# Softmax exponentials taken in one instruction for eight heads, and projection weights converted in sixteen pieces instead of eight

## The chip, the cores and the metric

The kernel runs on the eight cores of one Trainium2 chip. All cores run the same program on their own 2048 tokens and read the same weights. The metric is the device time in microseconds of the slowest core. A core has five engines that each run their own instruction list in order: TensorE (PE, matmuls; PEld is its weight load), VectorE (DVE), ScalarE (ACT), GpSimd (POOL) and SyncE (SP, which here only issues transfers). ACT issues transfers too.

## The reference

The layer is a "macaron": a half-weighted feed-forward network (FFN), an attention, and the same FFN again, each on a layernorm of the residual x of shape 4 x 4096 x 1024. The FFN's weights are first quantized to -1, 0 and 1.

```python
def _quantize(W):
    gamma = jnp.mean(jnp.abs(W))
    return jnp.clip(jnp.round(W / (gamma + EPS)), -1.0, 1.0)
h   = relu(x @ quantize(W1).T + b1);  out = h @ quantize(W2).T + b2      # FFN
q, k, v = x @ Wq.T, x @ Wk.T, x @ Wv.T                                   # 16 heads of 64
scores  = q k^T / 8 + mask      # mask: same block of 64, or one of the 16 global tokens; causal
out     = softmax(scores) v @ Wo.T
x = x + 0.5 * FFN(layernorm(x));  x = x + ATTN(layernorm(x));  x = x + 0.5 * FFN(layernorm(x))
```

Each query sees at most 80 keys: its block of 64 and the 16 global ones.

## The kernel before

The program records its instructions through a small helper that keeps one list for each engine and adds the semaphore waits from named reads and writes. For every engine but PE that includes waits on the engine's own earlier instructions: an instruction that reads or writes a named buffer waits until the last writer of that name is done, and a transfer also waits until the last transfer on its own semaphore has landed. An engine's instructions, and the transfers that it issues, leave its list in order.

The order of the work is as follows. First comes the layernorm of the first 512 tokens and the quantization of W1 and W2 into DRAM scratch (`w1q_s`, `w2q_s`); the passes over W2 are mixed into the first FFN's first half (`ffn1`). While `ffn2` of that first tile runs on PE and DVE, ACT converts the four projection weights Wq, Wk, Wv and Wo from 32 to 16 bits: lines 930 to 951. Each of eight pieces is a load of 2 MB into `vaug32` (L938, both halves `w2stg0` and `w2stg1`), an ACT activation of 128x4096 into one of three 16-bit buffers (L942), and a store of 1 MB to scratch (L947). All three are in ACT's list. All stores are on one semaphore, `qkvs`. After the eight pieces an empty DVE instruction (L953) takes all the staging buffers back, and the next layernorm starts with the ACT copy of L211.

Then come four tiles of 512 tokens (`for t in range(NT)`), each with layernorm, FFN (the first tile's is done already), layernorm, projections (`proj`), attention (`attn`), layernorm and the second FFN.

Attention of a tile goes over eight half-steps k (four pairs of query blocks, two groups of eight heads). The halves alternate between the PSUM areas SA and SB and between halves of `esrc`, `psb`, `ptsb` and `negm`. A half-step is: scores by PE (L550, L558); the maximum over the 80 keys of each head by DVE (L578, into `negm`, negated); eight ACT exponentials, one for each head, which read 80 columns of PSUM with that head's maximum as bias (L583, into `psb`); the mask by POOL (L592); sums, reciprocal and cast by DVE (L597, L602, L606); the scaling by POOL (L612); the transposes by PE (L625) with their copy by ACT (L631); and the product with V by PE (L652) with its copy by ACT (L661). The loop issues them in the following order, so PE's list holds scores(k), the transposes of k-1 and the product of k-2, and DVE's list holds the maximum of k+1 behind the sums and the cast of k.

```python
for k in range(NH):
    scores_stage(k)
    smx_stage(k)
    if k >= 1: pt_stage(k - 1)
    if k >= 2: av_stage(k - 2)
```

The buffer `esrc` (f32, two halves of 8 x 80) is allocated and not used. After the eight half-steps come the output projection (L739) and its additions to the residual (L745).

Of the kernel before, what the change touches and what calls it, by code (L numbers as in the profile page):

```python
# [10 lines left out]
AF = mybir.ActivationFunctionType  # L11
ALU = mybir.AluOpType
AX = mybir.AxisListType

B, S, D = 4, 4096, 1024
# [82 lines left out]
def build_nc():  # L98
# [6 lines left out]
    wqt = nc.dram_tensor("wqt", [D, D], F32, kind="ExternalInput").ap()  # L105
    wkt = nc.dram_tensor("wkt", [D, D], F32, kind="ExternalInput").ap()
    wvt = nc.dram_tensor("wvt", [D, D], F32, kind="ExternalInput").ap()
    wot = nc.dram_tensor("wot", [D, D], F32, kind="ExternalInput").ap()
# [14 lines left out]
    wq_s = nc.dram_tensor("wq_s", [128 * NCH * D], BF16, kind="Internal").ap()  # L123
    wk_s = nc.dram_tensor("wk_s", [128 * NCH * D], BF16, kind="Internal").ap()
    wv_s = nc.dram_tensor("wv_s", [128 * NCH * D], BF16, kind="Internal").ap()
    wo_s = nc.dram_tensor("wo_s", [128 * NCH * D], BF16, kind="Internal").ap()

    with ExitStack() as st:
# [4 lines left out]
        h = E(nc.sbuf_tensor("h", [128, NFC * T], BF16))  # L133
# [5 lines left out]
        esrc = E(nc.sbuf_tensor("esrc", [128, 2 * 8 * 80], F32))  # L139
        psb = E(nc.sbuf_tensor("psb", [128, 2 * 8 * 80], BF16))  # L140
        ptsb = E(nc.sbuf_tensor("ptsb", [128, 2 * 8 * 128], BF16))
        negm = E(nc.sbuf_tensor("negm", [128, 16], F32))
# [48 lines left out]
        tmps3 = [xsq[:, 0:4096], xsq[:, 4096:8192], attnf[:, 0:4096]]  # L191
        TMPAL = [["xb"], ["sq"], ["attnf"]]
# [3 lines left out]
        em = Em()  # L196
# [339 lines left out]
        def attn(t, xr, xrname):  # L536
# [30 lines left out]
            def smx_stage(k):  # L567
                p, g = halves[k]
                hp = k % 2
                Sreg = SA if hp == 0 else SB  # L570
                sbanks = bk(2 * hp, 2 * hp + 1)
                nmv = negm[:, 8 * hp:8 * hp + 8]
                smv = sums[:, 8 * hp:8 * hp + 8]
                esv = esrc[:, 640 * hp:640 * hp + 640]
                psv = psb[:, 640 * hp:640 * hp + 640]
                s3d = Sreg[:].rearrange("p (h k) -> p h k", h=8)[:, :, 0:80]
                em.op("vector",
                      lambda e, s3d=s3d, nmv=nmv: e.tensor_reduce(  # L578
                          nmv, s3d, axis=AX.X, op=ALU.max, negate=True),
                      reads=sbanks, writes=[f"negm{hp}"])  # L580
                for hh in range(8):
                    em.op("scalar",
                          lambda e, hh=hh, psv=psv, Sreg=Sreg, nmv=nmv: e.activation(  # L583
                              psv[:, 80 * hh:80 * hh + 80],
                              Sreg[:, 128 * hh:128 * hh + 80], AF.Exp,
                              bias=nmv[:, hh:hh + 1]),
                          reads=sbanks + [f"negm{hp}"], writes=[f"psb{hp}"])
                mask = maskq0 if (t == 0 and p == 0) else maskstd
                mname = "maskq0" if (t == 0 and p == 0) else "maskstd"
                mb = mask[:].rearrange("p k -> p () k").broadcast_to([128, 8, 80])  # L590
                em.op("gpsimd",
                      lambda e, mb=mb, psv=psv: e.tensor_tensor(  # L592
                          psv.rearrange("p (h k) -> p h k", h=8),
                          psv.rearrange("p (h k) -> p h k", h=8), mb, ALU.mult),
                      reads=[f"psb{hp}", mname], writes=[f"psb{hp}"])
                em.op("vector",
                      lambda e, psv=psv, smv=smv: e.tensor_reduce(  # L597
                          smv, psv.rearrange("p (h k) -> p h k", h=8),
                          axis=AX.X, op=ALU.add),
                      reads=[f"psb{hp}"], writes=[f"sums{hp}"])  # L600
                em.op("vector",
                      lambda e, hp=hp, smv=smv: e.reciprocal(  # L602
                          rinvf[:, 8 * hp:8 * hp + 8], smv),
                      reads=[f"sums{hp}"], writes=[f"rinvf{hp}"])
                em.op("vector",
                      lambda e, hp=hp: e.tensor_copy(rinvb[:, 8 * hp:8 * hp + 8],  # L606
                                                     rinvf[:, 8 * hp:8 * hp + 8]),
                      reads=[f"rinvf{hp}"], writes=[f"rinvb{hp}"])
                rb = rinvb[:, 8 * hp:8 * hp + 8].rearrange(
                    "p h -> p h ()").broadcast_to([128, 8, 80])  # L610
                em.op("gpsimd",
                      lambda e, rb=rb, psv=psv: e.tensor_tensor(  # L612
                          psv.rearrange("p (h k) -> p h k", h=8),
                          psv.rearrange("p (h k) -> p h k", h=8), rb, ALU.mult),
                      reads=[f"psb{hp}", f"rinvb{hp}"], writes=[f"psb{hp}"])
# [109 lines left out]
            for half in range(2):  # L725
# [5 lines left out]
                      reads=["o_s"], writes=[f"pjb{half}"], sem=f"pjb{half}")  # L731
            for jc in range(NCH):
                half = jc // 4
                buf = pjb[half]
                pview, bank = p4view(jc)
                for c in range(NCH):
# [5 lines left out]
                          reads=[f"pjb{half}", "attnf"], writes=bank)  # L742
# [5 lines left out]
                      reads=bank + [f"xr_{rhalf}"], writes=[f"xr_{rhalf}"])  # L748

        def xload(t, hf):  # L750
# [20 lines left out]
              reads=["rowm"], writes=["b2rb"])  # L771
        em.op("scalar", lambda e: e.activation(b2rb[0:1, 512:1024], rows2[0:1, 0:512], AF.Copy),
              reads=["rows2"], writes=["b2rb"])
# [6 lines left out]
            writes=["xgres"], sem="xg")  # L780
        ln(xres[0], "xres0", True)

        for c in range(NCH):
            stg = wstage[c % 2]
            src = w1t[c * 128:(c + 1) * 128, :]
            dma(lambda e, stg=stg, src=src: e.dma_start(stg, src), writes=[f"wst{c % 2}"],
                sem=f"stg{c % 2}")
            em.op("vector",
                  lambda e, stg=stg, c=c: e.tensor_reduce(
                      gacc1[:, c:c + 1], stg, axis=AX.X, op=ALU.add,  # L790
                      apply_absolute_value=True),
                  reads=[f"wst{c % 2}"], writes=["gacc1"])
        em.op("tensor", lambda e: e.matmul(SA[0:1, 0:NCH], onescol[:], gacc1[:],
                                           start=True, stop=True),
              reads=["gacc1", "onescol"], writes=bk(0))
        em.op("vector", lambda e: e.tensor_reduce(growtot[0:1, 0:1], SA[0:1, 0:NCH],
                                                  axis=AX.X, op=ALU.add),
              reads=bk(0), writes=["growtot"])
        em.op("scalar", lambda e: e.activation(throw[0:1, 0:1], growtot[0:1, 0:1], AF.Copy,
                                               scale=0.5 / (D * DFF), bias=0.5 * QEPS),  # L800
              reads=["growtot"], writes=["throw"])
        em.op("scalar", lambda e: e.activation(nthrow[0:1, 0:1], growtot[0:1, 0:1], AF.Copy,
                                               scale=-0.5 / (D * DFF), bias=-0.5 * QEPS),
              reads=["growtot"], writes=["nthrow"])
        em.op("tensor", lambda e: e.matmul(SA[:, 0:1], onesrow[:], throw[0:1, 0:1],
                                           start=True, stop=True),
              reads=["throw", "onesrow"], writes=bk(0))
        em.op("tensor", lambda e: e.matmul(SA[:, 512:513], onesrow[:], nthrow[0:1, 0:1],
                                           start=True, stop=True),
              reads=["nthrow", "onesrow"], writes=bk(1))  # L810
        em.op("scalar", lambda e: e.copy(thrc[:, 0:1], SA[:, 0:1]), reads=bk(0),
              writes=["thrc"])
        em.op("scalar", lambda e: e.copy(nthrc[:, 0:1], SA[:, 512:513]), reads=bk(1),
              writes=["nthrc"])

        for c in range(NCH):
            stg = wstage[c % 2]
# [4 lines left out]
                reads=[f"w1q{c % 2}"], writes=[f"wst{c % 2}"], sem=f"stg{c % 2}")  # L822
            em.op("vector",
                  lambda e, stg=stg, ta=ta: e.tensor_scalar(
                      ta, stg, thrc[:, 0:1], None, ALU.is_gt),
                  reads=[f"wst{c % 2}", "thrc"], writes=[f"tmp{ia}"] + TMPAL[ia])
            em.op("vector",
                  lambda e, stg=stg, tb=tb: e.tensor_scalar(
                      tb, stg, nthrc[:, 0:1], None, ALU.is_lt),
                  reads=[f"wst{c % 2}", "nthrc"], writes=[f"tmp{ib}"] + TMPAL[ib])  # L830
# [9 lines left out]
                  sem="w1qs", batch=True)  # L840
# [86 lines left out]
        ffn2(xres[0], "xres0", True)  # L927


        qi = 0  # L930
        for name, win, wscr, scale in (("q", wqt, wq_s, 0.125), ("k", wkt, wk_s, 1.0),
                                       ("v", wvt, wv_s, 1.0), ("o", wot, wo_s, 1.0)):
            for half in range(2):
                srcw = bass.AP(win.tensor, (half * 4) * 128 * D,
                               [[D, 128], [128 * D, 4], [1, D]])
                isl = qi % 3
                slot = tmps3[isl]
                em.op("scalar", lambda e, srcw=srcw: e.dma_start(  # L938
                    vaug32[:].rearrange("p (c i) -> p c i", c=4), srcw),
                    writes=["w2stg0", "w2stg1"], sem="stg20")  # L940
                em.op("scalar",
                      lambda e, scale=scale, slot=slot: e.activation(  # L942
                          slot, vaug32[:], AF.Copy, scale=scale),
                      reads=["w2stg0", "w2stg1"],
                      writes=[f"tmp{isl}"] + TMPAL[isl])
                em.op("scalar",
                      lambda e, wscr=wscr, half=half, slot=slot: e.dma_start(  # L947
                          bass.AP(wscr.tensor, half * 4096, [[8192, 128], [1, 4096]]),
                          slot),
                      reads=[f"tmp{isl}"], writes=[f"{name}_s"], sem="qkvs")  # L950
                qi += 1

        em.op("vector", lambda e: e.engine_nop(),  # L953
              writes=["xb", "sq", "wst0", "wst1", "tmp0", "tmp1",
# [130 lines left out]
```

How the kernel before makes its waits and increments, by code:

```python
        def emit(engobj, ename):  # L996
            for fn, waits, inc, semname in em.ops[ename]:
                for (e2, v) in waits:
                    engobj.wait_ge(sems[e2], v)
                if fn is not None:
                    ins = fn(engobj)
                    if inc:
                        ins.then_inc(sems[semname], inc)
```

## Time and profile before

| | us |
|---|---|
| median of the two runs shown | 2333.28 |
| lowest and highest of them | 2302.39, 2364.17 |
| the profiled execution's time | 2301.49 |
| its span on the slowest core (core 5) | 2299.9 |
| spans of all cores | 2279.3 to 2299.9 |
| PE busy, share of the span | 1548.4, 67% |
| DVE busy | 522.9, 23% |
| ACT busy | 480.9, 21% |
| POOL busy | 84.8, 4% |
| DMA, mean rate | 129 GB/s |

The span goes from the first to the last instruction of the slowest core; 1.6 us of the execution's time lie around it. Busy shares are means over stages that differ: in the two FFNs and the projections PE works nearly all the time, while in the softmax and in the weight conversion it mostly waits. The chain of work that ended last follows the end of the program back to what released each step, so it tells which engine's time counts in which stage.

### The profile page before, as it was taken

The page shows a single profiled execution, that of the slowest core. Times are in us where ns is not written, and L with a number is a line of the kernel's source. Part 1 is how long each engine was busy: PE and PEld are TensorE (multiplying, and loading weights), DVE is VectorE, ACT ScalarE, POOL GpSimd, SP SyncE. Part 2 cuts the span into 40 slices and gives each one's busy share as a digit, 9 for nine tenths or more (in the row PEclk, how much of TensorE's full clock was granted, in tenths as well). Part 3 has the DMA queues.
Part 4 walks back from the last instruction along what each step waited for, and adds up shares of the span by engine and source line. Part 5 has one row for each costly group of instructions (what it writes and reads, how often), then busy time and mean ns, then how long its engine had stood idle before and what let it go on. Part 6 is the DMA issues. An engine that isn't in the chain of part 4 may idle for free.

```text
span 2299.9 us, 22842 instructions; the slowest of 8 cores (2279.3 to 2299.9 us)
## 1 busy us (share of the span) xinstructions
PE 1548.4 (67%) x8676; PEld 728.7 (32%) x8676; DVE 522.9 (23%) x714; ACT 480.9 (21%) x813; POOL 84.8 (4%) x68
## 2 busy tenths in 40 slices
PE   1003226834954795998837968979279789793698
PEld 0001102411533342443423423435234334353243
DVE  4653552002032202002223011021230020212300
ACT  1001002122223310303142203021522031124230
POOL 0000000000012000000030000000300000002000
PEclk7556657976965997998959989989579989895799
DMA  5777896871230244441301453412104534221044
GB/s 177 263 264 246 257 274 202 262 250 73 74 111 1 75 145 146 147 147 37 108 3 54 146 166 117 139 56 74 56 19 146 184 103 146 78 75 56 0 147 146
DMA packets 218498, 297.33 MB, mean 129 GB/s; under 512 B 6164, under 2 KB 194582, under 8 KB 215064
## 3 DMA queue, kind: packets, MB, share of 16 engines
q1 hardware_dynamic: 188056, 253.93, 35.1%
q10 hardware_dynamic: 30336, 41.95, 5.5%
q8 instruction: 71, 1.16, 0.2%
q14 instruction: 35, 0.29, 0.0%
HBM read 262.31 MB, written 33.55 MB: 129 GB/s over the span
## 4 chain that ended last, share of the span: by engine, by line
PE 55%; DMA 20%; DVE 9%; ACT 8%; issue 4%; POOL 2%; SPq 0%; ACTq 0%; DVEq 0%; POOLq 0%
PE PSB L386 16%; PE PSB L341 16%; PE PSB L458 10%; PE PSB L477 5%; ACT psb L583 4%; DMA w2q_s<-xsq 3%; PE PSB L739 3%; DMA w1b<-w1q_s 3%; DMA vaug<-w2t 2%; POOL psb L592 2%; ACT xsq L211 2%; PE SA L218 2%; DMA h<-w1t 2%; DMA xres<-xfm 1%; DMA w1q_s<-xsq 1%
## 5 line engine op out<-in xcount | busy, mean ns | idle before, releaser
L341 PE MATMUL PSB<-xhat,w1b 128*128 128x512 bf16 x2048 | 481.3, 397 | 149.2 <-DMA w1b<-w1q_s 120.6
L386 PE MATMUL PSB<-h,w2b 128*128 128x512 bf16 x2048 | 457.8, 381 | 16.6 <-DMA w2b<-w2q_s 14.5
L341 PEld LDWEIGHTS PSB<-xhat,w1b 128*128 128x128 bf16 x2048 | 203.6, 101 | 407.9 <-issue 192.9
L346 ACT ACTIVATE h<-PSB,b1s 128x512 bf16<-128x512 f32 x256 | 176.0, 687 | 530.0 <-PE PSB L341 300.2
L386 PEld LDWEIGHTS PSB<-h,w2b 128*128 128x128 bf16 x2048 | 196.0, 98 | 260.8 <-issue 36.4
L397 DVE SCALAR_TENSOR_TENSOR xres<-PSB,xres 128x512 f32<-128x512 f32 x64 | 44.2, 691 | 880.6 <-PE PSB L391 763.0
L458 PE MATMUL PSB<-xhat,pjb 128*64 128x512 bf16 x1024 | 230.9, 390 | 11.9 <-DVE xhat L263 11.9
L458 PEld LDWEIGHTS PSB<-xhat,pjb 128*64 128x64 bf16 x1024 | 115.0, 112 | 127.4 <-issue 24.6
L625 PE MATMUL PSB<-ident,psb 128*80 128x128 bf16 x256 | 33.5, 311 | 172.4 <-POOL psb L612 172.4
L218 PE MATMUL SA<-xsq,onesmean 128*1 128x512 bf16 x96 | 41.7, 613 | 159.3 <-ACT xsq L211 159.3
L211 ACT ACTIVATE xsq<-xres 128x4096 bf16<-128x4096 f32 x12 | 43.4, 3617 | 472.1 <-DMA xres<-xfm 222.2
L477 PE MATMUL PSB<-pjb,xhat 128*64 128x512 bf16 x512 | 112.9, 382 | 4.1 <-DVE vaug L484 4.1
L484 DVE CAST vaug<-PSB 64x512 bf16<-64x512 f32 x64 | 43.7, 683 | 293.9 <-PE PSB L477 290.5
L592 POOL TENSOR_TENSOR psb<-psb,maskstd 128x640 bf16<-128x640 bf16 x30 | 41.7, 1391 | 1323.1 <-ACT psb L583 1323.1
L625 PEld LDWEIGHTS PSB<-ident,psb 128*80 128x80 bf16 x256 | 27.1, 181 | 174.7 <-issue 174.7
L477 PEld LDWEIGHTS PSB<-pjb,xhat 128*64 128x64 bf16 x512 | 56.6, 111 | 59.7 <-issue 6.7
L583 ACT ACTIVATE psb<-SA,negm 128x80 bf16<-128x80 f32 x128 | 41.9, 328 | 134.0 <-PE SB L558 90.2
L218 PEld LDWEIGHTS SA<-xsq,onesmean 128*1 128x1 bf16 x96 | 10.4, 114 | 183.8 <-issue 183.5
L739 PE MATMUL PSB<-attnf,pjb 128*128 128x512 bf16 x256 | 63.7, 416 | 3.8 <-ACT attnf L661 3.8
L597 DVE TENSOR_REDUCE sums<-psb 128x8 f32<-128x640 bf16 x32 | 26.2, 820 | 161.8 <-POOL psb L592 161.8
L213 DVE TENSOR_TENSOR xsq<-xsq 128x4096 bf16<-128x4096 bf16 x12 | 27.5, 2292 | 149.6 <-ACT xsq L211 149.6
L463 ACT ACTIVATE q_hd<-PSB 64x512 bf16<-64x512 f32 x64 | 37.8, 591 | 100.2 <-PE PSB L458 100.2
(120 smaller groups left out, 952.4 us busy)
## 6 DMA issues: line engine op xcount, KB each, us to landing
w1b<-w1q_s SPq DMA_DIRECT2D x64, 1024.0 KB, 6.3
w2b<-w2q_s SPq DMA_DIRECT2D x64, 1024.0 KB, 6.5
h<-w1t SPq DMA_DIRECT2D x16, 2048.0 KB, 9.8
vaug<-w2t SPq DMA_DIRECT2D x32, 1024.0 KB, 6.8
pjb<-wk_s SPq DMA_DIRECT2D x10, 1024.0 KB, 5.8
xres<-xfm SPq DMA_DIRECT2D x8, 1024.0 KB, 8.0
pjb<-wq_s SPq DMA_DIRECT2D x8, 1024.0 KB, 10.9
pjb<-wv_s SPq DMA_DIRECT2D x8, 1024.0 KB, 5.8
```

Source lines behind the costliest of these rows:

```text
L211: em.op("scalar", lambda e: e.activation(xsq[:, 0:4096], xr[:], AF.Copy), reads=["xr_lo", "xr_hi"], writes=["xb"])
L218: lambda e, c=c: e.matmul(SA[0:1, 0:T], onesmean[:], xsq[:, c * T:(c + 1) * T], start=(c == 0), stop=(c == NCH - 1)),
L341: lambda e, lhs=lhs, c=c, pview=pview: e.matmul(pview, lhs, xhat[:, c * T:(c + 1) * T], start=(c == 0), stop=(c == NCH - 1)),
L346: lambda e, j=j, pview=pview: e.activation(h[:, j * T:(j + 1) * T], pview, AF.Relu, bias=b1s[:, j:j + 1]),
L386: lambda e, buf=buf, c2=c2, pview=pview: e.matmul(pview, buf[:, c2 * 128:(c2 + 1) * 128], h[:, c2 * T:(c2 + 1) * T], start=(c2 == 0), stop ...
L397: lambda e, k=k, pview=pview: e.scalar_tensor_tensor(xr[:, k * T:(k + 1) * T], pview, 0.5, xr[:, k * T:(k + 1) * T], ALU.mult, ALU.add),
L458: lambda e, lhs=lhs, c=c, pview=pview: e.matmul(pview, lhs, xhat[:, c * T:(c + 1) * T], start=(c == 0), stop=(c == NCH - 1)),
L477: lambda e, buf=buf, c=c, blk=blk, pview=pview: e.matmul(pview[0:64, :], xhat[:, c * T + blk * 64:c * T + blk * 64 + 64], buf[:, c * 512:( ...
L583: lambda e, hh=hh, psv=psv, Sreg=Sreg, nmv=nmv: e.activation(psv[:, 80 * hh:80 * hh + 80], Sreg[:, 128 * hh:128 * hh + 80], AF.Exp, bias=n ...
L592: lambda e, mb=mb, psv=psv: e.tensor_tensor(psv.rearrange("p (h k) -> p h k", h=8), psv.rearrange("p (h k) -> p h k", h=8), mb, ALU.mult),
L625: lambda e, hh=hh, ph=ph, psv=psv: e.transpose(PSB2_bf[0:80, ph * 1024 + 128 * hh: ph * 1024 + 128 * hh + 128], psv[:, 80 * hh:80 * hh + 8 ...
L739: lambda e, lhs=lhs, c=c, pview=pview: e.matmul(pview, lhs, attnf[:, c * T:(c + 1) * T], start=(c == 0), stop=(c == NCH - 1)),
```

## The change

There are two edits. In `smx_stage` the eight ACT exponentials with a bias are replaced by one DVE addition and one ACT exponential. The DVE instruction adds the negated maximum, broadcast over the 80 keys, to the scores of all eight heads, reading PSUM and writing `esrc` in SBUF as f32; the ACT instruction takes the exponential of all 640 columns of `esrc`. Which instructions read the PSUM scores changes with it: now DVE alone.

In the conversion of the projection weights, eight pieces of 2 MB become sixteen of 1 MB. A piece is loaded into one half of `vaug32`, alternately, each half with a name and a semaphore of its own; the activation has 128x2048; the store has 512 KB and stays on `qkvs`. In ACT's list the order is load, activation, store for each piece, as it was.

```diff
--- before.py
+++ after.py
@@ -578,13 +578,14 @@
                       lambda e, s3d=s3d, nmv=nmv: e.tensor_reduce(
                           nmv, s3d, axis=AX.X, op=ALU.max, negate=True),
                       reads=sbanks, writes=[f"negm{hp}"])
-                for hh in range(8):
-                    em.op("scalar",
-                          lambda e, hh=hh, psv=psv, Sreg=Sreg, nmv=nmv: e.activation(
-                              psv[:, 80 * hh:80 * hh + 80],
-                              Sreg[:, 128 * hh:128 * hh + 80], AF.Exp,
-                              bias=nmv[:, hh:hh + 1]),
-                          reads=sbanks + [f"negm{hp}"], writes=[f"psb{hp}"])
+                nb = nmv.rearrange("p h -> p h ()").broadcast_to([128, 8, 80])
+                em.op("vector",
+                      lambda e, s3d=s3d, nb=nb, esv=esv: e.tensor_tensor(
+                          esv.rearrange("p (h k) -> p h k", h=8), s3d, nb, ALU.add),
+                      reads=sbanks + [f"negm{hp}"], writes=[f"esrc{hp}"])
+                em.op("scalar",
+                      lambda e, psv=psv, esv=esv: e.activation(psv, esv, AF.Exp),
+                      reads=[f"esrc{hp}"], writes=[f"psb{hp}"])
                 mask = maskq0 if (t == 0 and p == 0) else maskstd
                 mname = "maskq0" if (t == 0 and p == 0) else "maskstd"
                 mb = mask[:].rearrange("p k -> p () k").broadcast_to([128, 8, 80])
@@ -927,28 +928,27 @@
         ffn2(xres[0], "xres0", True)
 
 
-        qi = 0
-        for name, win, wscr, scale in (("q", wqt, wq_s, 0.125), ("k", wkt, wk_s, 1.0),
-                                       ("v", wvt, wv_s, 1.0), ("o", wot, wo_s, 1.0)):
-            for half in range(2):
-                srcw = bass.AP(win.tensor, (half * 4) * 128 * D,
-                               [[D, 128], [128 * D, 4], [1, D]])
-                isl = qi % 3
-                slot = tmps3[isl]
-                em.op("scalar", lambda e, srcw=srcw: e.dma_start(
-                    vaug32[:].rearrange("p (c i) -> p c i", c=4), srcw),
-                    writes=["w2stg0", "w2stg1"], sem="stg20")
-                em.op("scalar",
-                      lambda e, scale=scale, slot=slot: e.activation(
-                          slot, vaug32[:], AF.Copy, scale=scale),
-                      reads=["w2stg0", "w2stg1"],
-                      writes=[f"tmp{isl}"] + TMPAL[isl])
-                em.op("scalar",
-                      lambda e, wscr=wscr, half=half, slot=slot: e.dma_start(
-                          bass.AP(wscr.tensor, half * 4096, [[8192, 128], [1, 4096]]),
-                          slot),
-                      reads=[f"tmp{isl}"], writes=[f"{name}_s"], sem="qkvs")
-                qi += 1
+        for qi in range(16):
+            name, win, wscr, scale = [("q", wqt, wq_s, 0.125), ("k", wkt, wk_s, 1.0),
+                                      ("v", wvt, wv_s, 1.0), ("o", wot, wo_s, 1.0)][qi // 4]
+            qr = qi % 4
+            stg = vstg[qi % 2]
+            isl = qi % 3
+            outb = tmps3[isl][:, 0:2048]
+            srcw = bass.AP(win.tensor, (qr * 2) * 128 * D,
+                           [[D, 128], [128 * D, 2], [1, D]])
+            em.op("scalar", lambda e, stg=stg, srcw=srcw: e.dma_start(
+                stg.rearrange("p (c i) -> p c i", c=2), srcw),
+                writes=[f"w2stg{qi % 2}"], sem=f"stg2{qi % 2}")
+            em.op("scalar",
+                  lambda e, scale=scale, stg=stg, outb=outb: e.activation(
+                      outb, stg, AF.Copy, scale=scale),
+                  reads=[f"w2stg{qi % 2}"], writes=[f"tmp{isl}"] + TMPAL[isl])
+            em.op("scalar",
+                  lambda e, wscr=wscr, qr=qr, outb=outb: e.dma_start(
+                      bass.AP(wscr.tensor, qr * 2048, [[8192, 128], [1, 2048]]),
+                      outb),
+                  reads=[f"tmp{isl}"], writes=[f"{name}_s"], sem="qkvs")
 
         em.op("vector", lambda e: e.engine_nop(),
               writes=["xb", "sq", "wst0", "wst1", "tmp0", "tmp1",
```

## Rows read from the trace of the kernel before

**Rows 1.** The page's chain that ended last: shares by engine, then by line

```profile
PE 55%; DMA 20%; DVE 9%; ACT 8%; issue 4%; POOL 2%; SPq 0%; ACTq 0%; DVEq 0%; POOLq 0%
PE PSB L386 16%; PE PSB L341 16%; PE PSB L458 10%; PE PSB L477 5%; ACT psb L583 4%; DMA w2q_s<-xsq 3%; PE PSB L739 3%; DMA w1b<-w1q_s 3%; DMA vaug<-w2t 2%; POOL psb L592 2%; ACT xsq L211 2%; PE SA L218 2%; DMA h<-w1t 2%; DMA xres<-xfm 1%; DMA w1q_s<-xsq 1%
```

**Rows 2.** Timeline of one softmax step, third tile (start us, duration us, what)

```profile
1624.92 0.82 DVE L578 TENSOR_REDUCE negm<-SA 128x8 f32<-128x640 f32 x1
1625.06 1.25 POOL L612 TENSOR_TENSOR psb<-psb,rinvb 128x640 bf16<-128x640 bf16 x1 [1.65 <-DVE rinvb L606]
1625.84 3.27 ACT L583 ACTIVATE psb<-SA,negm 128x80 bf16<-128x80 f32 x8 [3.06 <-DVE negm L578]
...
1628.82 0.20 PE L558 MATMUL SB<-kg_hd,q_hd 64*64 64x16 bf16 x2
1629.00 1.00 ACT L631 COPY ptsb<-PSB 80x1024 bf16<-80x1024 bf16 x1
1629.25 1.39 POOL L592 TENSOR_TENSOR psb<-psb,maskstd 128x640 bf16<-128x640 bf16 x1 [2.94 <-ACT psb L583]
1630.74 0.82 DVE L597 TENSOR_REDUCE sums<-psb 128x8 f32<-128x640 bf16 x1 [5.00 <-POOL psb L592]
...
1632.14 0.82 DVE L578 TENSOR_REDUCE negm<-SB 128x8 f32<-128x640 f32 x1
```

**Rows 3.** Single lines: count, ns min/median/max, first and last start, shapes

```profile
L583 ACT ACTIVATE psb<-SA,negm x128: 327/328/329, 670.7 to 2125.7; 128x80 bf16<-128x80 f32 x128
...
L578 DVE TENSOR_REDUCE negm<-SA x16: 823/824/825, 669.8 to 2121.8; 128x8 f32<-128x640 f32 x16
...
L397 DVE SCALAR_TENSOR_TENSOR xres<-PSB,xres x64: 690/692/692, 410.0 to 2294.7; 128x512 f32<-128x512 f32 x64
...
L213 DVE TENSOR_TENSOR xsq<-xsq x12: 2291/2292/2293, 20.3 to 2162.5; 128x4096 bf16<-128x4096 bf16 x12
...
L243 ACT ACTIVATE rowrb<-rowr x12: 629/630/630, 28.1 to 2170.8; 1x512 bf16<-1x512 f32 x12
...
L211 ACT ACTIVATE xsq<-xres x12: 3617/3617/3617, 16.5 to 2158.8; 128x4096 bf16<-128x4096 f32 x12
```

**Rows 4.** Chain that ended last, 400 to 560 us (start us, us, what)

```profile
by line: DMA vaug<-wvt 17.1%; DMA vaug<-wkt 16.3%; DMA vaug<-wqt 14.9%; ACT xsq L942 13.6%; DMA vaug<-wot 12.2%; ACT attnf L942 4.5%; issue 3.2%; DMA wo_s<-xsq 2.4%; ACT xsq L211 2.3%; PE SA L218 2.2%; DVE xhat L263 1.6%; PE SA L224 1.5%; A
...
402.68 10.31 DMA vaug<-wqt
...
413.12 3.63 ACT xsq L942
416.81 0.34 ACTq L947
417.18 13.59 DMA vaug<-wqt
...
518.93 9.54 DMA vaug<-wot
...
532.25 3.90 DMA wo_s<-xsq
...
536.49 3.63 ACT xsq L211
```

**Rows 5.** Timeline: last instruction of the first FFN (start us, us, what)

```profile
485.77 0.17 DVE L417 SCALAR_TENSOR_TENSOR xgres<-SA,xgres 128x16 f32<-128x16 f32 x1 [0.52 <-PE SA L412]
```

**Rows 6.** DMA rate, 486 to 536 us in 40 slices of 1.25 us

```profile
GB/s 3 0 0 111 413 269 180 354 403 410 344 33 0 0 0 229 400 210 341 410 429 426 79 0 0 0 138 387 275 265 423 416 419 193 0 0 0 184 419 236
```

**Rows 7.** Transfers of 1 MB (L850) and 512 KB (L912): issues, then time to landing

```profile
L850 SPq DMA_DIRECT2D vaug<-w2t x16: 367/368/3070, 191.7 to 262.4; - x16
...
DMA to landing us min/median/max: 4.8/6.4/13.1
...
L912 ACTq DMA_DIRECT2D w2q_s<-xsq x11: 366/366/366, 278.3 to 375.1; - x11
...
DMA to landing us min/median/max: 3.2/5.5/12.2
```

## The prediction

> **What bounds the kernel now.** I read the chain that ended last first, by engine and by line: PE holds 55% of it, DMA 20%, and the lines of the change show as ACT L583 with 4% and, spread over small entries, the loads of the weight conversion [rows 1]. So the two edits touch two stretches of the path, and each has to be priced from its own stretch.
>
> The softmax stretch I read in the timeline of one half-step [rows 2]. The maximum starts at 1624.92, the exponentials at 1625.84, the mask at 1629.25, the sums at 1630.74, the next maximum at 1632.14: a step of 7.22 us in which one engine works at a time. The next maximum starts where the cast behind the sums ends, because it stands behind it in DVE's list; its scores have long been there (the last matmul on SB ends at 1629.02). So every microsecond between maximum and mask is on the path. The step occurs 32 times: 16 maxima on SA [rows 3] and as many on SB.
>
> The conversion stretch I read in the chain from 400 to 560 us [rows 4]. It goes load, activation, store, load, without a break, from 402.68 until the layernorm's copy at 536.49. The FFN beside it ended at 485.94 [rows 5], 50 us earlier. So this stretch is on the path too, from its first load to its last store, and the loads alone are 60.5% of the 160 us shown, 96.8 us.
>
> **Edit one, the softmax.** Removed: from the exponentials' start to the mask's start 3.41 us, of which 3.27 are eight activations and 0.14 the hand-over to POOL [rows 2]. One activation takes 327 ns [rows 3], eight would be 2.62; the pitch is (3.27 - 0.33)/7 = 0.42 us, since each writes the same name and waits for the one before.
>
> Added on ACT: one activation of 640 columns, f32 from SBUF, without a bias from a buffer. Two such rows are L243 with 512 columns, 630 ns, and L211 with 4096, 3617 ns [rows 3]: 0.833 ns a column, so 0.630 + 128 x 0.000833 = 0.74 us. High end 0.80: the bias form takes 327 ns for 80 columns where this line gives 270, 0.06 more. Low end 0.68: the copy L631, 1.00 us for 1024 columns [rows 2], less 384 x 0.000833.
>
> Added on DVE: the addition, PSUM and SBUF in, f32 out, 128x640. The trace has none of this shape. Nearest are L578, which reads the same PSUM view, 824 ns, and L397, PSUM and SBUF in and f32 out, 692 ns for 512 columns, which at the same rate is 0.865 for 640 [rows 3]. I take 0.83. The low end is a bf16 product of SBUF operands, L213, 2292 ns for 4096, 0.56 ns a column: 0.36 + 0.15 = 0.51. The high end is 0.83 plus a wait for POOL: the scaling of the step before runs from 1625.06 to 1626.31, and the addition would start at 1625.84, so up to 0.47 more, 1.30. The hand-over from DVE to the next instruction is 0.10 (0.92 - 0.82) [rows 2].
>
> So a step changes by 3.41 - (0.83 + 0.10) - (0.74 + 0.14) = 1.60 us less, 7.22 to 5.62; ends 3.41 - 0.61 - 0.82 = 1.98 and 3.41 - 1.40 - 0.94 = 1.07. The next thing that could be late is PE: scores for the step after end 4.10 us after a maximum starts (1629.02 - 1624.92) and would be wanted at 5.62, so 1.5 us of cover stay. Behind the exponential in ACT's list stand the copies L631 and L661, 1.00 and 0.59 us; with 0.74 that is 2.3 of 5.62, so the transposes' copy and the product with V behind it aren't late either. The new wait, addition for maximum, holds up only the sums, which need its result anyway. Over 32 steps: 32 x 1.60 = 51.2 us less, ends 63.4 and 34.2.
>
> **Edit two, the conversion.** It gives each half of the staging buffer its own name, but the list of ACT stays load, activation, store. A store waits for its activation, and the next load stands behind that store. In the trace the load at 417.18 follows the store at 416.81 [rows 4], 0.37 us later, in list order. So load i+1 isn't issued before activation i is done, two buffers or one; nothing overlaps that did not before, and every piece pays its fixed parts.
>
> Activations: 8 x 3.62 become 16 of 2048 columns, 0.630 + 1536 x 0.000833 = 1.91 us. From its end to the store 0.07 and from there to the load 0.37 [rows 4]. Before, 8 x (3.62 + 0.44) = 32.5; after, 16 x (1.91 + 0.44) = 37.6: 5.1 more.
>
> Loads: the same bytes, but eight fixed parts more. How large one is, I read in the last cycle, where no other queue moves bytes. Store issue at 518.56, load issue at 518.93, landing 9.54 later at 528.47 [rows 4]. The rate in slices of 1.25 us [rows 6] is 138, 387, 275, 265, 423, 416, 419, 193 from 518.50 on: traffic from about 519.3 to 527.8, 8.5 us for the store's 1 MB and the load's 2 MB. The two ends without traffic, 0.7 and 0.6, are 1.4 us that a half-size piece keeps, while 8.5 halve. So eight more cost 8 x 1.4 = 11.2 us. Low end 0, if pieces halved exactly. High end 2.5: a 512 KB store lands in 3.2 us at best [rows 7] against 3.90 for 1 MB [rows 4], so 0.7 is what half the bytes save and 2.5 stays; 20 us. The 1.4 makes a load of 1 MB behind its small store take about 5.3 us, between the quickest 1 MB load, 4.8, and the median, 6.4 [rows 7]. The Trainium skill (DMA: Bandwidth & Descriptors, Anatomy of one DMA) gives about 2.0 us fixed for a DMA whatever its size, measured on another issuing path, which is more than the 1.4 seen here: by it the eight would cost 16.0 and the whole sum would be 2270.7.
>
> The last store is half as large: 3.90 to 3.2, 0.7 less. Sum of edit two: 5.1 + 11.2 - 0.7 = 15.6 us more; ends 4.4 and 24.4.
>
> **Sum.** 2301.5 - 51.2 + 15.6 = 2265.9, so 2266 us, 1.5% under the profiled execution's 2301.49. That execution lies 31.8 us under the median of the two runs shown, 2333.28, and close to the lower of them; the forecast is for executions like it.
>
> **The rivals.**
> (a) DVE and POOL get in each other's way: the addition reads SBUF while POOL's scaling still runs. Then 0.47 us in the 28 steps that have a scaling before them, 13.2 us: 2279. For it: no row shows DVE reading SBUF beside POOL. Against it: the scaling takes 1.25 us beside the maximum, the mask 1.39 alone [rows 2], so overlap as such costs nothing. The Trainium skill (SBUF — State Buffer, Who interferes with whom) lets a DVE instruction collide with GpSimd only with two SBUF inputs or in its two-port modes; this one has one input in PSUM; no run here shows it yet.
> (b) Pieces halve exactly, with no fixed part: 2301.5 - 51.2 + 4.4 = 2255, just over 2% faster. Against it stand the slices without traffic [rows 6].
> (c) The change does in edit two what the two buffers suggest: loads run ahead of activations. Then the stretch falls to its loads, 96.8 us and a last piece of about 2.4 and 3.2, from 133.8 in all (536.49 - 402.68), some 31 less: 2301.5 - 51.2 - 31 = 2219. Against it stands the list order.
> (d) Slower than before: the 16 stores share one semaphore, so a store waits in ACT's list until the last one has landed, and the next load behind it. It begins to decide when a 512 KB store takes longer than a piece's cycle, 5.3 + 2.35 = 7.7 us, and wipes out the gain at (133.8 + 51.2)/16 = 11.6 us a piece. Small stores landed in 3.2 to 12.2 us, median 5.5 [rows 7]; were all at 12.2 with 0.4 for issuing, the stretch would be 16 x 12.6 = 202 us, 68 more: 2301.5 - 51.2 + 68 = 2318. The median speaks against it.
>
> **How the numbers follow.** The forecast's mechanism 0.72, (a) 0.12, (b) 0.08, (c) 0.03, (d) 0.05. The likeliest one's own range is 2252 to 2282. The bounds of both edits together give 2301.5 - 63.4 + 4.4 = 2243 and 2301.5 - 34.2 + 24.4 = 2292. The range for 8 in 10 reaches from 2242 to 2300, a little past these since the runs shown lie above the profiled one. Faster by over 2% (about what a measurement of this kernel can tell from no change) means under 2255.5: (c), most of (b) and the low edge of the first, 0.18. Slower by over 2% needs more than (d): 0.02. Within 2%: 0.80.
>
> **What would show it.** In the changed kernel's softmax timeline: maximum 0.82, addition 0.83, exponential 0.74, and a step of 5.62 us; a wait of the addition until the scaling's end would be (a). In the conversion: sixteen loads, each issued after a store, a landing of about 5.3 us once the FFN has ended, a cycle of 7.7, and the layernorm's copy some 15 us later than before; a load that is issued before an activation ends would be (c), a store that idles for the one before it (d). The forecast is wrong if PE's scores end after the maximum is free to start, or if the addition takes much over 0.9 us.

## The result and the profile after

| | before | after |
|---|---|---|
| median, us | 2319.17 (10 runs) | 2277.33 (11 runs) |
| ratio, 95% interval | | 0.990 (0.987 to 0.993) |
| profiled execution, us | 2301.49 | 2273.98 |
| spans of the cores, us | 2279.3 to 2299.9 | 2249.9 to 2272.4 |

Some executions of any of these kernels run some per cent longer, at a lower granted clock (0.76 to 0.80 in one of the changed kernel, 0.81 to 0.82 in the others); the ratios leave them out and the medians don't, so the two medians lie further apart than the ratio says. The changed kernel is 1% faster. The forecast was 2266, 35.6 us under the profiled execution of before; the profiled executions lie 27.5 apart.

The first edit did what the sum said. The timeline of one softmax step of the changed kernel, third tile (start us, duration us, engine, line, what):

```profile
1622.35 0.82 DVE L578 TENSOR_REDUCE negm<-SA 128x8 f32<-128x640 f32 x1
1622.56 1.25 POOL L613 TENSOR_TENSOR psb<-psb,rinvb 128x640 bf16<-128x640 bf16 x1 [1.65 <-DVE rinvb L607]
1623.28 0.82 DVE L583 TENSOR_TENSOR esrc<-SA,negm 128x640 f32<-128x640 f32 x1
...
1624.20 0.74 ACT L587 ACTIVATE psb<-esrc 128x640 bf16<-128x640 f32 x1 [3.64 <-DVE esrc L583]
...
1625.08 1.39 POOL L593 TENSOR_TENSOR psb<-psb,maskstd 128x640 bf16<-128x640 bf16 x1 [1.26 <-ACT psb L587]
...
1626.34 0.20 PE L558 MATMUL SB<-kg_hd,q_hd 64*64 64x16 bf16 x2
1626.57 0.82 DVE L598 TENSOR_REDUCE sums<-psb 128x8 f32<-128x640 bf16 x1 [2.47 <-POOL psb L593]
...
1627.91 0.82 DVE L578 TENSOR_REDUCE negm<-SB 128x8 f32<-128x640 f32 x1
```

Against [rows 2]: the maximum starts at 1622.35, the addition (L583) at 1623.28, the one exponential (L587) at 1624.20, the mask (L593) at 1625.08, the next maximum at 1627.91. A step is 5.56 us where it was 7.22, and the forecast had 5.62. The last scores for the next step end at 1626.54, 1.37 us before they are wanted, so PE isn't late. The two new instructions, with count, ns min/median/max, first and last start (the first line is of SA alone, 16 of the 32 steps):

```profile
L583 DVE TENSOR_TENSOR esrc<-SA,negm x16: 824/825/826, 702.2 to 2099.6; 128x640 f32<-128x640 f32 x16
...
L587 ACT ACTIVATE psb<-esrc x32: 736/737/738, 703.1 to 2106.0; 128x640 bf16<-128x640 f32 x32
```

The second edit cost more than the sum said. The chain that ended last, conversion stretch of the changed kernel's slowest core (start us, us, what):

```profile
403.01 6.75 DMA vaug<-wqt
...
522.65 0.34 ACTq L948
...
523.02 5.67 DMA vaug<-wvt
...
528.77 1.92 ACT attnf L944
...
530.75 0.34 ACTq L948
...
531.12 5.67 DMA vaug<-wot
...
556.69 6.01 DMA vaug<-wot
...
564.77 2.65 DMA wo_s<-xsq
...
567.83 3.63 ACT xsq L211
```

It holds sixteen loads, from 403.01 to the layernorm's copy at 567.83, 164.8 us; before it was 133.8 [rows 4]. A quiet cycle (one with no other queue's transfers beside it), from the store issue at 522.65 to that at 530.75, is 8.10 us: a load of 5.67, an activation of 1.92, issues. The other quiet loads take up to 6.34. The forecast had 5.3 for the load and 7.7 for the cycle. The rate of the core's transfers from 522.5 to 566.5 us, in slices of 1.1 us:

```profile
GB/s 48 376 246 320 413 26 0 0 287 287 335 372 149 0 0 164 313 287 320 339 7 0 0 164 320 264 320 354 7 0 0 220 290 223 328 346 22 0 0 343
```

A piece moves for about five slices at a mean near 315 GB/s, where the large pieces had 370 [rows 6] (3.15 MB in 8.5 us): 1.57 MB, the load's and the store's together, take about 5.0 us (4.6 to 5.3 in the five whole pieces shown) and not the 4.25 that half of 8.5 would be.

Since each core has its own stretch, the table has it for all: from the start of the conversion's first load to the start of the layernorm's copy (L211) behind it. A row is one execution of its kernel, and rows with the same conversion lie up to 3.8 us apart (160.8 and 157.0). Where no ratio stands, the kernel ran once.

| kernel | stretch, mean of 8 cores | lowest to highest | ratio of time to before (95%) |
|---|---|---|---|
| before | 132.2 | 129.7 to 134.8 | |
| after | 160.8 | 155.8 to 165.2 | 0.990 (0.987 to 0.993) |
| e1_softmax_only | 132.6 | 130.2 to 135.7 | 0.973 (0.965 to 0.981) |
| e11_softmax_timed, the same again | 131.2 | 128.4 to 134.3 | 0.977 (0.974 to 0.980) |
| e2_pieces_only | 157.0 | 153.3 to 160.3 | 1.013 (1.008 to 1.017) |
| e5_late8 | 118.2 | 117.1 to 120.4 | |
| e6_late16 | 145.1 | 142.5 to 150.2 | |
| e7_8stores | 142.3 | 136.9 to 149.0 | |
| e8_8loads | 141.3 | 137.1 to 144.5 | |
| e4_swap | 130.5 | 127.5 to 135.4 | |
| e9_swap_timed, the same again | 129.7 | 127.2 to 133.1 | 0.975 (0.972 to 0.977) |
| e3_load_ahead | 120.5 | 117.4 to 123.8 | 0.969 (0.963 to 0.975) |
| e10_ahead_timed, the same again | 121.9 | 116.1 to 127.5 | 0.972 (0.969 to 0.974) |

### The profile page after: what moved, and what is told of

The parts are those of the page before. It is cut to its first block, busy times and chain, and to the rows that moved or that the text cites. A ratio compares the mean times of both kernels' runs of the same rounds, so it can differ in the third digit from the quotient of the medians.

```text
span 2272.4 us, 22495 instructions; the slowest of 8 cores (2249.9 to 2272.4 us)
## 1 busy us (share of the span) xinstructions
PE 1546.9 (68%) x8676; PEld 728.5 (32%) x8676; DVE 547.7 (24%) x746; ACT 425.2 (19%) x597; POOL 84.8 (4%) x68
## 4 chain that ended last, share of the span: by engine, by line
PE 57%; DMA 21%; DVE 10%; ACT 6%; issue 3%; POOL 2%; SPq 0%; ACTq 0%; DVEq 0%; POOLq 0%
PE PSB L386 17%; PE PSB L341 17%; PE PSB L458 10%; PE PSB L477 5%; DMA w2q_s<-xsq 3%; PE PSB L740 3%; DMA vaug<-w2t 3%; DMA w1b<-w1q_s 2%; POOL psb L593 2%; ACT xsq L211 2%; PE SA L218 2%; DMA vaug<-wkt 2%; DMA vaug<-wqt 2%; DMA w1q_s<-xsq 1%; DMA xres<-xfm 1%
## 5 line engine op out<-in xcount | busy, mean ns | idle before, releaser
L386 PEld LDWEIGHTS PSB<-h,w2b 128*128 128x128 bf16 x2048 | 196.2, 98 | 254.8 <-issue 30.8
L211 ACT ACTIVATE xsq<-xres 128x4096 bf16<-128x4096 f32 x12 | 43.4, 3617 | 468.5 <-DMA xres<-xfm 219.9
L593 POOL TENSOR_TENSOR psb<-psb,maskstd 128x640 bf16<-128x640 bf16 x30 | 41.7, 1391 | 1268.4 <-ACT psb L587 1268.4
L213 DVE TENSOR_TENSOR xsq<-xsq 128x4096 bf16<-128x4096 bf16 x12 | 27.5, 2292 | 183.0 <-ACT xsq L211 183.0
L355 PE MATMUL SA<-xghat,w1b 128*128 128x16 bf16 x256 | 11.4, 171 | 71.9 <-ACT hg L360 71.9
L587 ACT ACTIVATE psb<-esrc 128x640 bf16<-128x640 f32 x32 | 23.6, 737 | 191.6 <-DVE esrc L583 191.6
## 6 DMA issues: line engine op xcount, KB each, us to landing
pjb<-wq_s SPq DMA_DIRECT2D x8, 1024.0 KB, 10.6
```

Source lines behind the costliest of these rows:

```text
L211: em.op("scalar", lambda e: e.activation(xsq[:, 0:4096], xr[:], AF.Copy), reads=["xr_lo", "xr_hi"], writes=["xb"])
L386: lambda e, buf=buf, c2=c2, pview=pview: e.matmul(pview, buf[:, c2 * 128:(c2 + 1) * 128], h[:, c2 * T:(c2 + 1) * T], start=(c2 == 0), stop ...
L593: lambda e, mb=mb, psv=psv: e.tensor_tensor(psv.rearrange("p (h k) -> p h k", h=8), psv.rearrange("p (h k) -> p h k", h=8), mb, ALU.mult),
```

## The experiments

**The two edits apart.** The first kernel keeps the new softmax and takes the old conversion; the cut is against the changed kernel, as are all below.

```diff
-        for qi in range(16):
...
+        for name, win, wscr, scale in (("q", wqt, wq_s, 0.125), ("k", wkt, wk_s, 1.0),
+                                       ("v", wvt, wv_s, 1.0), ("o", wot, wo_s, 1.0)):
+            for half in range(2):
...
```

> Edit one alone, the conversion stays at eight pieces of 2 MB. Theory (the softmax gained what was forecast, the conversion lost about twice what was forecast): the softmax step stays at 5.55 us as in the changed kernel, 32 x 1.67 = 53 us less, so about 2247 us and a ratio of 0.977 to before; the conversion stretch stays at 130 to 134 us. Rival (part of the softmax gain is given back elsewhere, and the conversion cost little): 2262 to 2272 us, a ratio above 0.983.

Measured: a median of 2244.28 us, a ratio of 0.973 in the first and 0.977 in the second set of runs, so about 61 and 53 us less. From the first maximum to the output projection's first matmul the four tiles take 63.4 + 64.4 + 63.1 + 63.8 = 254.8 us before and 49.9 + 50.6 + 50.3 + 49.9 = 200.7 after. The 54.1 us between them are the whole gain of this edit as far as the ratios tell; none of it is seen to be given back later. The rival, which had it below 39 us, falls.

The second kernel is the other half: the old softmax and sixteen pieces.

```diff
-                      lambda e, psv=psv, esv=esv: e.activation(psv, esv, AF.Exp),
...
+                for hh in range(8):
...
```

> Edit two alone, the softmax stays at eight exponentials. Theory: the conversion stretch of the slowest core grows from about 133 to about 164 us as in the changed kernel, nothing behind it gives that back, so about 2330 us and a ratio of 1.010 to 1.014. Rival (it costs what the prediction's sum said, 15.6 us): 2317 us, a ratio of 1.007 or less.

Measured: a median of 2325.58 us, a ratio of 1.013, 29 us more, with the lower end of the interval at 19, so the rival's 15.6 falls. The stretch grew by 24.8 us as a mean over the cores and by 28.7 in the changed kernel. So the edits add up to within a few us, and the question is what in the stretch costs about twice the forecast's 15.6.

**Is it the FFN's loads beside it?** Two kernels with the new softmax whose conversion waits until the first FFN's last addition to the residual, one with eight pieces and one with sixteen. Their time isn't compared, since the cover is given up.

```diff
             em.op("scalar", lambda e, stg=stg, srcw=srcw: e.dma_start(
                 stg.rearrange("p (c i) -> p c i", c=2), srcw),
-                writes=[f"w2stg{qi % 2}"], sem=f"stg2{qi % 2}")
+                reads=["xr_hi"], writes=[f"w2stg{qi % 2}"], sem=f"stg2{qi % 2}")
```

That is the one with sixteen pieces; the other has the same word in the load of the eight.

> Edit one, and eight pieces of 2 MB whose first load waits until the first FFN has added its last result, so that no other queue moves bytes beside the conversion. This kernel is for the stretch, not for its time. From the quiet cycles of the kernel before, 13.6 to 14.6 us, eight make 109 to 117 us. To be set against the same with sixteen pieces.

> Both edits, sixteen pieces of 1 MB whose first load waits until the first FFN has added its last result. From the quiet cycles of the changed kernel, 8.0 to 8.8 us, sixteen make 128 to 140 us, 20 to 25 more than eight large ones. Theory (most of the loss is a fixed part of each piece, which the prediction put too low): the difference to eight pieces is 20 to 25 us of the 31 lost. Rival (the loss comes from the FFN's loads beside it): the difference is the forecast's 15 us or less, and the rest goes with the FFN's loads.

The chain that ended last, core 7, of e5_late8 (start us, us, what), from its first load to its last store:

```profile
476.02 7.76 DMA vaug<-wqt
...
487.98 9.58 DMA vaug<-wqt
...
501.69 12.80 DMA vaug<-wkt
...
575.53 9.59 DMA vaug<-wot
...
588.89 3.89 DMA wo_s<-xsq
```

And of e6_late16, also core 7:

```profile
467.32 4.76 DMA vaug<-wqt
...
474.62 5.93 DMA vaug<-wqt
...
593.09 6.33 DMA vaug<-wot
...
601.86 6.01 DMA vaug<-wot
...
609.95 2.65 DMA wo_s<-xsq
```

The stretches are 118.2 and 145.1 us, a little longer than was expected of both since the projection's first loads still fall into them (beside those a load of e5 takes 12.80). Their difference is 26.9, against 28.7 with the FFN beside it. So the FFN's loads have next to no part in the loss, and the rival falls. The lines also give the prices free of other queues' transfers. The first load of each has no store ahead of it: 7.76 us for 2 MB, 4.76 for 1 MB (the lowest of the eight cores; the medians are 8.05 and 4.89). A straight line through the two has 3.0 us for a megabyte and 1.8 whatever the size. With the store of the piece before issued 0.37 us ahead, the 2 MB take 9.58 and the 1 MB about 6.0 (5.93, 6.33 and 6.01 shown): the large store adds 1.8, the one of half the size 1.2. Two small loads with their stores take 12.0 where a large one takes 9.6: 2.4 us for each extra piece, 1.8 from the load's own fixed part and 0.6 from the store's, as far as two sizes of each can tell.

**Loads or stores?** One kernel keeps sixteen loads and activations and stores every two pieces at once; another keeps sixteen activations and stores and loads two pieces at once. Both have the new softmax.

```diff
...
-                      bass.AP(wscr.tensor, qr * 2048, [[8192, 128], [1, 2048]]),
-                      outb),
...
+            if qi % 2 == 1:
...
+                          bass.AP(wscr.tensor, qr * 4096, [[8192, 128], [1, 4096]]),
+                          slot),
...
```

> Both edits, sixteen loads of 1 MB and sixteen activations, but one store of 1 MB for every two pieces. It tells whether the fixed part is the loads' or the stores'. If the loads': eight store issues of 0.37 us go, 3 us, and the stretch stays at 158 to 163 us. If half of it is the stores': the loads without a store ahead of them land in about 4.8 us, and the stretch falls to 145 to 152 us.

```diff
...
-                           [[D, 128], [128 * D, 2], [1, D]])
...
+            if qi % 2 == 0:
+                srcw = bass.AP(win.tensor, (qr * 2) * 128 * D,
+                               [[D, 128], [128 * D, 4], [1, D]])
+                em.op("scalar", lambda e, srcw=srcw: e.dma_start(
+                    vaug32[:].rearrange("p (c i) -> p c i", c=4), srcw),
+                    writes=["w2stg0", "w2stg1"], sem="stg20")
```

> Both edits, sixteen activations and sixteen stores as in the changed kernel, but one load of 2 MB for every two pieces. Theory (the loss is the eight extra loads' fixed part, 2.3 us and more each, and their place behind a store): eight cycles of about 8.5 to 9.5 us for a load, two activations and issues 4.7, and up to 0.7 of waiting for the first small store: the stretch, as a mean over the cores, is 130 to 140 us against 132 before and 161 in the changed kernel. Rival (small activations and small stores make the loss): it stays above 150.

ACT's timeline of e7_8stores, core 3 (start us, duration us, what):

```profile
504.28 1.91 ACT L945 ACTIVATE attnf<-vaug 128x2048 bf16<-128x2048 f32 x1 [7.51 <-DMA vaug<-wvt]
504.30 0.38 ACTq L941 DMA_DIRECT2D vaug<-wvt  x1
509.20 1.91 ACT L945 ACTIVATE attnf<-vaug 128x2048 bf16<-128x2048 f32 x1 [3.01 <-DMA vaug<-wvt]
511.19 0.34 ACTq L950 DMA_DIRECT2D wv_s<-attnf  x1
511.56 0.46 ACTq L941 DMA_DIRECT2D vaug<-wot  x1
519.24 1.91 ACT L945 ACTIVATE xsq<-vaug 128x2048 bf16<-128x2048 f32 x1 [8.13 <-DMA vaug<-wot]
```

The stretch fell to 142.3 us, but not for the reason that was expected. The loads without a store ahead do land in 4.8 us (504.30 to the activation at 509.20, with the hand-over), as expected, while those behind the doubled store take 7 to 7.6, so two loads cost 12 us as before. What went is an activation: the load at 504.30 is issued 0.02 us after the activation at 504.28 began. Eight activations of 1.91 us and eight store issues of 0.37 make 18.2 of the 18.5 us that went. A transfer in ACT's list does not wait for an activation ahead of it to end, only for its own semaphores. The expectation had taken the list for stricter than it is.

The chain that ended last of e8_8loads, core 5:

```profile
500.72 8.37 DMA vaug<-wvt
...
509.17 1.92 ACT xsq L945
...
511.15 2.99 DMA wv_s<-xsq
...
514.26 0.33 ACTq L949
...
514.62 8.84 DMA vaug<-wot
```

With eight loads the stretch is 141.3 us, 19.5 less than with sixteen, and 9.1 above eight whole pieces, a little more than was expected. The rival's 150 falls, but the 19.5 isn't the price of the eight extra loads, since this kernel has a wait of its own. ACT's timeline of the same stretch (start us, duration us, what):

```profile
511.53 1.91 ACT L945 ACTIVATE attnf<-vaug 128x2048 bf16<-128x2048 f32 x1 [0.45 <-ACT xsq L945]
514.26 0.33 ACTq L949 DMA_DIRECT2D wv_s<-attnf  x1
```

The second activation ends at 513.44, and its store is issued at 514.26, behind the landing of the first store (511.15 + 2.99), since all stores are on one semaphore. Such waits add up to 15.9 us, as a mean over the cores. In the changed kernel no store waits: each is issued 0.08 us after its activation's end.

What the eight extra loads cost is read from the traces of before and after themselves. The chain that ended last, changed kernel, 400 to 580 us:

```profile
by line: DMA vaug<-wkt 21.0%; DMA vaug<-wqt 19.0%; DMA vaug<-wvt 14.9%; DMA vaug<-wot 13.5%; ACT xsq L944 11.7%; ACT attnf L944 5.3%; ACTq L948 2.8%; ACT xsq L211 2.0%; PE SA L218 2.0%; issue 1.9%; DMA wo_s<-xsq 1.5%; PE SA L224 1.4%; PE PS
```

The loads hold 68.4% of these 180 us, 123.1 us. Added up on every core from issue to landing, and with the activations and the last store taken the same way, the stretch divides as follows (us, mean of the eight cores; the forecast's 5.1 is for the second and third rows together):

| | before | after | more | forecast |
|---|---|---|---|---|
| loads | 95.1 | 119.0 | 23.9 | 11.2 |
| activations | 28.9 | 30.6 | 1.6 | 5.1 |
| issues and hand-overs | 4.2 | 8.6 | 4.4 | |
| last store | 3.9 | 2.6 | -1.2 | -0.7 |
| stretch | 132.2 | 160.8 | 28.7 | 15.6 |

The loads are the larger part of the loss by far. The same sum over e2 gives 20.1 us more for them, and over e5 and e6 22.2, so 2.5 to 3.0 us for each extra load, with the quiet price of 2.4 below that.

**The list order.** In the changed kernel load i+1 stands behind store i, which waits for activation i. The next kernel exchanges the two (`wload`, `wconv` and `wstore` stand for the three instructions of a piece, which are unchanged).

```diff
+        wload(0)
         for qi in range(16):
-            wload(qi)
             wconv(qi)
+            if qi + 1 < 16:
+                wload(qi + 1)
             wstore(qi)
```

> Both edits, with one exchange in ACT's list: load i+1 stands ahead of store i, still behind activation i, so loads and activations stay apart as in the changed kernel. Theory (in the changed kernel a piece's load queues behind the store that was issued 0.37 us before it, and pays for its bytes): a load lands in 4.8 us or a little more once the FFN has ended, instead of 5.7 to 6.3, and the stretch is 10 to 20 us shorter than 165. Rival (the load's time is its own fixed part and bytes): landings stay near 6 us and the stretch within 5 us of 165.

> Both edits with load i+1 ahead of store i in ACT's list, timed. In the first look the loads were issued 0.02 us after an activation had started, so they fly beside it. Theory (the store's wait for its activation is what held the next load): the stretch is 128 to 135 us again, so about 2247 us, a ratio near 0.975, equal to the softmax edit alone. Rival (the time depends on more than the stretch): a ratio above 0.985.

ACT's timeline of e9_swap_timed, core 0:

```profile
500.65 1.91 ACT L949 ACTIVATE xsq<-vaug 128x2048 bf16<-128x2048 f32 x1 [3.57 <-DMA vaug<-wot]
500.67 0.37 ACTq L939 DMA_DIRECT2D vaug<-wot  x1
502.64 0.34 ACTq L958 DMA_DIRECT2D wo_s<-xsq  x1
506.65 1.91 ACT L949 ACTIVATE xsq<-vaug 128x2048 bf16<-128x2048 f32 x1 [4.09 <-DMA vaug<-wot]
```

The load at 500.67 is issued 0.02 us after the activation at 500.65 began, and the next activation starts 6.0 us after the last, the load's own time. So the first of the two expectations was wrong about what this kernel does: it doesn't only change the place of the store, it lets load and activation overlap, and it can't tell how much of a load is the store ahead of it (e5 and e6 do). The stretch is 130.5 and 129.7 us, the ratio 0.975 (0.972 to 0.977), that of the softmax edit alone. One exchanged pair of instructions takes back the whole loss.

**Two loads ahead.** Both halves of the buffer are filled before the first activation, and load i+2 follows store i.

```diff
+        wload(0)
+        wload(1)
         for qi in range(16):
-            wload(qi)
             wconv(qi)
             wstore(qi)
+            if qi + 2 < 16:
+                wload(qi + 2)
```

> Both edits, but in ACT's list two loads stand ahead of the first activation and load i+2 stands right behind store i, so that a load flies while the other half is converted. Theory (the list order, not the buffers, kept loads and activations apart): per two pieces a load of 6 us and 2.35 us of activation and issue, 4.2 us a piece, or the traffic of 1.5 MB a piece at 350 GB/s, 4.3 us, plus the FFN's 8 MB beside it; the stretch falls from 165 to 95 to 115 us, so 2205 to 2225 us, a ratio of about 0.965. Rival (the transfers are the limit already, the activations hidden or not): the stretch stays above 145 us and the time above 2250 us.

> Both edits with two loads ahead, timed again beside the softmax edit alone on the same chip. From the stretches of the first look (120 against 133 us) it should be 12 us faster than the softmax edit alone: a ratio to before of about 0.969. Rival: within 3 us of it.

> The softmax edit alone, timed again beside the kernel with two loads ahead: a ratio of about 0.975.

The stretch is 120.5 and 121.9 us, above the 95 to 115 expected and below the rival's 145; the ratio is 0.969 and 0.972. Beside the softmax edit alone, on the same chip, it is 0.972 (0.969 to 0.974) to 0.977 (0.974 to 0.980): about 0.5%, or 12 us, where the stretches say 9 to 12, with the ends of the two intervals touching at 0.974. Against the exchanged pair of e9 (0.975) the difference is not shown. The transfers of e10_ahead_timed, core 5, from 400 to 516 us: busy share in 40 slices, then the two queues with packets, MB and share (q10 carries the conversion, q1 the FFN's weights and the first 2 MB of the projection's):

```profile
DMA  6977999899887999999899999999989978996934
...
q10 hardware_dynamic: 6656, 25.17, 64.0%
q1 hardware_dynamic: 8320, 8.39, 26.4%
```

The two queues keep the core's transfer engines 90% busy for the whole stretch, so little is left there for further overlap to fill; that the transfers now set its length is read from this share and was not tried. They move 33.6 MB in 116 us, 290 GB/s, where the expectation had counted 350. This version beats both kernels: 0.972 against the changed kernel's 0.990.

## Why the prediction was right or wrong

**The bound and the places: right.** Both stretches were on the path. Each edit alone moved the time by about what its stretch moved: 54.1 us in the softmax against 61 and 53 by the ratios of 0.973 and 0.977, 24.8 to 28.7 in the conversion against 29 by 1.013.

**Edit one: right in mechanism and size.** Forecast 51.2 us less, measured 54.1. The addition takes 825 ns (forecast 0.83 us), the exponential 737 ns (0.74), and the step is 5.56 us (5.62). A regular step fell by 1.67 and not by 1.60, mostly since the next maximum starts 2.83 us after the mask (1627.91 - 1625.08) where it was 2.89; that is 2 of the 2.9 us between 51.2 and 54.1. The rest is that some steps before took up to 7.9 us, and fewer after took up to 5.9. Rival (a) falls: POOL's scaling runs from 1622.56 to 1623.81 and the addition from 1623.28 to 1624.10, both with their usual times, and none of the 32 additions takes over 826 ns. That agrees with the rule of the Trainium skill that was named there (SBUF — State Buffer, Who interferes with whom): one input in SBUF, no collision, 0.53 us of overlap and 825 ns.

**Edit two: right in mechanism, wrong in size.** That nothing overlaps, since the next load stands behind a store that waits, was right; e9 shows it by taking that order away. The step that failed is the term for the eight extra loads, 8 x 1.4 = 11.2 us. Measured, the eight cost 23.9 us in the changed kernel, and 2.4 us each where nothing else moves (e5 and e6). The 1.4 were the time without any traffic in one cycle, and the rest, 8.5 us, was taken to halve. It didn't: a piece of half the size moves for about 5.0 us and not 4.25. The rate lines show the slower slices in every piece, large or small: 275 and 265 between 387 and 423 in the large one [rows 6], 246 between 376 and 413 in a small one. The sum also has a slip: the 1.4 is counted from the store's issue, so it holds the 0.37 us from there to the load's, which the activations' 0.44 counts too. By the prediction's own 5.3 us for a small load, two take 10.6 where a large one takes 9.54, 1.0 more, so some 8 us for eight. So the fixed part of a transfer was here more than the time in which nothing moves; it is what two sizes of it leave when a straight line is put through them, 1.8 for the load and 0.6 for the store. The text's own high end, 2.5 from two store sizes [rows 4, 7], was the better reading, and it was used as an end only. The Trainium skill's figure of about 2.0 (DMA: Bandwidth & Descriptors, Anatomy of one DMA), which is for another issuing path and by which the sum would have been 2270.7, was nearer than the 1.4 too.

**The other terms.** An activation of 2048 columns takes 1.91 us, as forecast. The last store took 2.65 where 3.90 stood before, 1.2 less; forecast 0.7. So the stretch as a whole: forecast 15.6 more, measured 28.7 as a mean over the cores, 26.9 without the FFN beside it. The 28.7 lies past the prediction's own high end of 24.4 for this edit. Of it 23.9 are the loads, and 4.8 the activations, issues and last store, for which the sum had 4.4.

**The sum.** -54.1 + 28.7 = -25.4, against -27.5 between the profiled executions and -35.6 forecast. The range of 2242 to 2300 holds the time, and within 2% was right. The loads' term was 12.7 us short, and the softmax, 2.9 better than forecast, hid a part of that by luck.

**The other rivals.** (b), pieces that halve exactly, is refuted by 2 x 6.0 against 9.6 us. (d), stores that wait for each other, didn't come up in the changed kernel: a small store lands in 3.3 to 3.4 us in the quiet part and the next is issued 8 us later; where two stood closer together (e8) it did. (c), loads that run ahead, did not happen, and where it was made to (e10) the stretch fell by 10 us against before, not by 31: with loads ahead the transfer engines are 90% busy, and the loads take longer beside each other and the stores: on core 5 of e10 the medians of the four matrices are 7.6 to 12.8 us, where the changed kernel's slowest core has 6.7 for all. The 31 had left that out.

## What to carry to other kernels

A second buffer buys nothing while the load that would fill it stands in one engine's list behind an instruction that waits for the first buffer's work; move the load ahead of that wait, not only into another buffer. To price the splitting of a transfer, take two sizes of it from the trace and put a line through them, with the store that runs ahead of it included; the gaps without traffic alone were too small here. Where two edits have opposite signs, look for the one whose price is least certain, since it sets what is left of the sum.

## What the runs showed of the hardware that was not expected

A transfer that stands in ACT's list behind an activation, and needs nothing from it, is issued 0.02 us after the activation begins (504.30 after 504.28, 500.67 after 500.65). In e5 and e6, where the eight cores convert the same weights with no FFN loads beside them, a load of 2 MB takes 7.76 us at best and one of 1 MB 4.76 (medians 8.05 and 4.89); a store issued 0.37 us ahead by the same engine makes them 9.58 and about 6.0. A store on a semaphore whose last transfer hasn't landed holds ACT's list: 15.9 us in e8.
